# Two attention layers and two expert layers in one kernel: bias vectors, weights, query and key parts, edge rows and x come in by another order of transfers

**Profiler page.** One profiled execution on the slowest core, in us unless ns is written; L12 is line 12 of the kernel. 1 busy time (PEld: TensorE's weight loads), 2 busy tenths in 40 slices (PEclk: granted clock), 3 DMA queues, 4 the chain that ended last, 5 costly groups with the idle time before them and its releaser, 6 DMA issues. The chain is left out here.

```text
span 1503.0 us, 28124 instructions
## 1 busy us (share of the span) xinstructions
PE 1163.0 (77%) x9830; PEld 712.9 (47%) x9830; DVE 1021.0 (68%) x3410; ACT 832.9 (55%) x1652; POOL 659.5 (44%) x789
## 2 busy tenths in 40 slices
PE   1388998989884779979336788898898725999983
PEld 0134444444443657858212344444444323887862
DVE  5488888888614846747369778888974155676773
ACT  2127777766552756747222566677656314776861
POOL 3113456454113377720256644434511126773276
PEclk9999999999986889989755789999999755999996
DMA  4835545556003116886255324443320043888423
GB/s 122 138 65 139 138 127 147 137 135 152 33 16 114 41 43 207 242 169 202 76 112 117 94 52 89 103 103 82 84 44 24 8 154 52 248 260 209 154 65 93
DMA packets 120776, 172.44 MB, mean 115 GB/s; under 512 B 23350, under 2 KB 90486, under 8 KB 117366
## 3 DMA queue, kind: packets, MB, share of 16 engines
q1 hardware_dynamic: 109500, 149.40, 37.0%
q0 software_dynamic: 9984, 20.47, 7.7%
q10 hardware_dynamic: 1152, 0.79, 0.3%
HBM read 111.82 MB, written 58.77 MB: 114 GB/s over the span
## 5 line engine op out<-in xcount | busy, mean ns | idle before, releaser
L930 DVE CUSTOM_DVE_ANT_0 a_row_ps<-a_row_ps,a_rowbias 128x512 f32<-128x512 f32 (+3 forms) x512 | 233.8, 524 | 51.4 <-PE a_row_ps L694 33.1
L930 DVE CUSTOM_DVE_ANT_0 m_row_ps<-m_row_ps,m_rowmask 128x512 f32<-128x512 f32 (+3 forms) x512 | 233.8, 524 | 40.5 <-PE m_row_ps L694 40.2
L806 ACT ACTIVATE m_prob<-m_col_ps 128x512 f32<-128x512 f32 (+1 forms) x384 | 174.5, 529 | 93.0 <-PE m_col_ps L314 92.9
L806 ACT ACTIVATE a_prob<-a_col_ps 128x512 f32<-128x512 f32 (+1 forms) x384 | 174.5, 529 | 85.2 <-PE a_col_ps L269 85.0
L694 PE MATMUL a_row_ps<-a_ks,a_qs 64*128 64x512 bf16 (+3 forms) x512 | 126.0, 331 | 53.7 <-DVE a_rowmax L930 28.7
L694 PE MATMUL m_row_ps<-m_ks,m_qs 64*128 64x512 bf16 (+3 forms) x512 | 129.3, 337 | 46.0 <-DVE m_rowmax L930 27.0
L688 PE MATMUL m_col_ps<-m_qs,m_ks 64*128 64x512 bf16 (+3 forms) x512 | 119.8, 319 | 28.3 <-ACT m_prob L806 19.2
L1620 DVE TENSOR_TENSOR f_hl<-f_hid,f_hh 128x512 fp32r<-128x512 f32 x124 | 92.4, 769 | 66.1 <-ACT f_hh L1451 64.5
L688 PE MATMUL a_col_ps<-a_qs,a_ks 64*128 64x512 bf16 (+3 forms) x512 | 115.4, 313 | 22.6 <-ACT a_prob L806 14.3
L1620 DVE TENSOR_TENSOR g_hl<-g_hid,g_hh 128x512 fp32r<-128x512 f32 x124 | 83.4, 694 | 45.2 <-ACT g_hh L1451 43.3
L1250 POOL DMA_INDIRECT f_xg<-x_rows,f_index x92 | 90.7, 986 | 38.7 <-issue 26.8
(11 more groups left out here) (399 smaller groups left out, 2948.9 us busy)
## 6 DMA issues: line engine op xcount, KB each, us to landing
f_w<-w_halves SPq DMA_DIRECT2D x46, 512.0 KB
g_w<-w_halves SPq DMA_DIRECT2D x46, 512.0 KB, 4.8
qk_parts<-a_qkp SPq DMA_DIRECT2D x96, 128.0 KB, 2.3
qk_parts<-m_qkp SPq DMA_DIRECT2D x96, 128.0 KB
w_halves<-a_pair SPq DMA_DIRECT2D x18, 512.0 KB, 3.4
a_qs<-qk_parts SPq DMA_DIRECT2D x16, 384.0 KB
a_ks<-qk_parts SPq DMA_DIRECT2D x16, 384.0 KB
m_qs<-qk_parts SPq DMA_DIRECT2D x16, 384.0 KB
```

What stands on the lines that cost most here:

```text
L806: nc.scalar.activation(prob[h % NPB][:, SEQ * i:SEQ * i + width], col_ps[i][:, 0:width], ACT.Exp).then_inc(s["exp_done"], 1)
L930: ins = nc.vector.tensor_tensor_reduce(row_ps[i][:, col:col + width], row_ps[i][:, col:col + width], bias, 1.0, MASK, ALU.add, ALU.max, ro ...
```

**Old kernel.**

| | before |
|---|---|
| median of 3 runs | 1512.77 us (1510.51 to 1513.0) |
| time of the profiled execution | 1505.37 us |
| its span | 1503.0 us |
| its granted TensorE clock, mean | 0.886 |
| busy share PE, DVE, ACT, POOL | 77%, 68%, 55%, 44% |
| first and last row maximum of layer a | 60.8 and 405.0 us |
| first and last row maximum of layer m | 777.9 and 1145.0 us |
| DMA moved | 172.44 MB, mean 115 GB/s |

**Computes.**

```python
x = x + attn_a(_layernorm(x))   # causal, 16 heads of 8, a learned bias by distance, softmax
x = x + ffn(_layernorm(x))      # 8 experts, top 2 by a gate, plus one shared expert, hidden 512
x = x + attn_b(_layernorm(x))   # causal, 16 heads of 8, scaled scores, softmax
x = x + ffn(_layernorm(x))
# attn_a
sim = jnp.einsum('bhid,bhjd->bhij', q, k)
rp_bucket = _rel_pos_bucket_causal(n)
sim = sim + jnp.transpose(rel_emb[rp_bucket], (2, 0, 1)) * SCALE + causal
out = jnp.einsum('bhij,bhjd->bhid', softmax(sim), v)
```

**Modification.** Weights and biases of a layer get tiles of their own for the whole kernel: those of layer a are loaded by ScalarE's queue in the block of the constants, those of layer m during expert layer f. rel_emb and its one-hot table are loaded in the first block by SyncE and have their own tile; the look-up is TensorE's first work in the layer, the vectors are made on VectorE between the statistics and the norm of batch 0, and the row vector is stored and spread first, the key vectors after the loads of q and k. Each of the three parts of q and k is stored once in place of once per term (6 stores a batch in place of 12), and loaded by runs of terms (3 for q and 3 for k per half in place of 1 and 1; the first batch loads parts 0 and 1 for all heads as soon as they are written). The rows at the edges of qs and ks come from a constant input, not from two memsets on VectorE and four broadcast loads; zeros are a constant input too. x is loaded by batches in place of batch 0 and the rest.

```diff
+RUNS = [[(0, 0, 1, 3), (3, 1, 1, 2), (5, 2, 1, 1)], [(5, 0, 1, 1), (3, 0, 2, 1), (0, 0, 3, 1)]]
-HALF_DMAS = 3
+HALF_DMAS = 7
...
+class Weights:
+    def load(self, sp, w):
+        self.sets += 1
+        for n in ("wq", "wk", "wv", "wo"):
+            sp.dma_start(self.of[n][:], w[n]).then_inc(self.loaded, 16)
+        sp.dma_start(self.bias_q[:], w["bq"].unsqueeze(1)).then_inc(self.loaded, 16)
+        sp.dma_start(self.bias_k[:], w["bk"].unsqueeze(1)).then_inc(self.loaded, 16)
+        sp.dma_start(self.bias_v[:], w["bv"].partition_broadcast(P)).then_inc(self.loaded, 16)
+        sp.dma_start(self.bias_o[:], w["bo"].partition_broadcast(P)).then_inc(self.loaded, 16)
...
     @block.sync
     def _(sp):
-        for sem, blocks in zip(loaded, (slice(0, KB), slice(KB, NBLK))):
-            sp.dma_start(resid[:, blocks, :], rows[:, blocks, :]).then_inc(sem, 16)
-        sp.dma_start(gate.w[:], gate.given[0]).then_inc(gate.loaded, 16)
-        sp.dma_start(gate.b[:], gate.given[1].partition_broadcast(P)).then_inc(gate.loaded, 16)
+        sp.dma_start(resid[:, 0:KB, :], rows[:, 0:KB, :]).then_inc(loaded[0], 16)
+        relative.load(sp)
+
+    @block.scalar
+    def _(act):
+        held.load(act, w)
...
     def spread_rows(self, sp):
+        sp.wait_ge(self.s["row_vec_ready"], 1)
+        self.store(sp, 3, "row_stored")
+        sp.wait_ge(self.s["row_stored"], 16)
         self.spread(sp, 3, self.rowbias, 0, P, 2 * P, 2 * P, "row_spread")

     def spread_keys(self, sp):
+        sp.wait_ge(self.s["vec_ready"], 1)
+        for t in range(3):
+            self.store(sp, t, "stored")
+        sp.wait_ge(self.s["stored"], 48)
         for t in range(3):
             self.spread(sp, t, self.keybias, TILE * t, TILE, 0, NEAR, "key_spread")
...
             def store_parts(m, par, which, part):
                 sp.wait_ge(s[f"part_{'qk'[which]}"], m * 3 + part + 1)
-                for t, used in enumerate((QPARTS, KPARTS)[which]):
-                    if used == part:
-                        sp.dma_start(scratch[par, which, t].rearrange("d h n -> h d n"),
-                                     qkp[which][:, part]).then_inc(s[f"{'qk'[which]}_written"], 16)
+                sp.dma_start(scratch[par, which, part].rearrange("d h n -> h d n"),
+                             qkp[which][:, part]).then_inc(s[f"{'qk'[which]}_written{part}"], 16)
+
+            def load_run(m, par, which, run, heads, half):
+                term, part, parts, repeats = RUNS[which][run]
+                for p in range(part, part + parts):
+                    sp.wait_ge(s[f"{'qk'[which]}_written{p}"], (m + 1) * 16)
+                dst = (qs, ks)[which][ROWG * par + HD * term:ROWG * par + HD * (term + parts * repeats), heads, :]
+                of = scratch[par, which, part:part + parts, :, heads, :]
+                if repeats > 1:
+                    of = of.broadcast_to([repeats, HD, heads.stop - heads.start, SEQ])
+                else:
+                    of = of.rearrange("t d h n -> (t d) h n")
+                sp.dma_start(dst, of).then_inc(s[f"half{half}_loaded{par}"], 16)

             def load_half(m, par, half):
                 heads = slice(HH * half, HH * (half + 1))
-                for which, dst in enumerate((qs, ks)):
-                    sp.wait_ge(s[f"{'qk'[which]}_written"], (m + 1) * 16 * TERMS)
-                    of = scratch[par, which, :, :, heads, :].rearrange("t d h n -> (t d) (h n)")
-                    sp.dma_start(dst[ROWG * par:ROWG * par + TERMS * HD, heads, :], of).then_inc(s[f"half{half}_loaded{par}"], 16)
+                for run in range(PARTS):
+                    for which in range(2):
+                        load_run(m, par, which, run, heads, half)
...
-                if 0 <= like + 2 < NB:
+                if like == -2:
+                    tables.spread_rows(sp)
+                    for part in range(PARTS):
+                        for which in range(2):
+                            store_parts(0, par, which, part)
+                        if part > 0:
+                            for which in range(2):
+                                load_run(0, par, which, part - 1, slice(0, H), 0)
+                    for half in range(2):
+                        for which in range(2):
+                            load_run(0, par, which, PARTS - 1, slice(HH * half, HH * (half + 1)), half)
+                    load_edges(1)
+                    tables.spread_keys(sp)
+                    if loaded:
+                        for n in range(2, NB):
+                            load_x(sp, n)
+                        sp.dma_start(gate.w[:], gate.given[0]).then_inc(gate.loaded, 16)
+                        sp.dma_start(gate.b[:], gate.given[1].partition_broadcast(P)).then_inc(gate.loaded, 16)
+                elif 0 <= like + 2 < NB:
...
-                    if like == -2 and h == 2:
-                        tables.look_up(pe)
+            tables.look_up(pe)
             run(step)
...
                     mix(like + 2)
                     norm_stats(b + 2)
+                    if like == -2:
+                        tables.make_vectors(dve)
                     norm(b + 2)
...
                     if like == -2 and h == 0:
-                        nc.vector.memset(ks[:].bitcast(F32), TWO_ONES).then_inc(s["k_set"], 1)
-                        nc.vector.memset(qs[:].bitcast(F32), 0.0).then_inc(s["q_set"], 1)
+                        tables.make_parts(dve)
```

More of the change, by code:

```diff
@@ L48 @@
 KPARTS = [0, 1, 2, 0, 1, 0]
-TERMS = len(QPARTS)
+TERMS, PARTS = len(QPARTS), 3
+RUNS = [[(0, 0, 1, 3), (3, 1, 1, 2), (5, 2, 1, 1)], [(5, 0, 1, 1), (3, 0, 2, 1), (0, 0, 3, 1)]]
 ROWG = P // 2
-HALF_DMAS = 3
+HALF_DMAS = 7
 MROW = TERMS * HD
@@ L114, in __init__, with sb, ready, load @@
         self.loaded = ctx.enter_context(nc.semaphore("gate_loaded"))
-def load_constants(nc, ctx, x, resid, ident, identb, half_power, loaded, gate):
+class Weights:
+    def __init__(self, nc, ctx):
+        def sb(name, shape):
+            return ctx.enter_context(nc.sbuf_tensor("held_" + name, shape, F32))
+        self.of = {n: sb(n, [P, D]) for n in ("wq", "wk", "wv", "wo")}
+        self.bias_q, self.bias_k = sb("bias_q", [P, 1]), sb("bias_k", [P, 1])
+        self.bias_v, self.bias_o = sb("bias_v", [P, D]), sb("bias_o", [P, D])
+        self.loaded, self.sets = ctx.enter_context(nc.semaphore("held_loaded")), 0
+    def load(self, sp, w):
[6 more added lines that the diff above has]
+        sp.dma_start(self.bias_o[:], w["bo"].partition_broadcast(P)).then_inc(self.loaded, 16)
+    def ready(self, eng):
+        eng.wait_ge(self.loaded, 128 * self.sets)
+class RelativeInput:
+    def __init__(self, nc, ctx, rel_emb, onehot):
+        tile = ctx.enter_context(nc.sbuf_tensor("relative_in", [BUCKETS, H + 2 * NV], F32))
+        self.given = rel_emb, onehot
+        self.rel, self.hot = tile[:, 0:H], tile[:, H:].rearrange("b (t n) -> b t n", t=2)
+        self.loaded = ctx.enter_context(nc.semaphore("relative_loaded"))
+    def load(self, sp):
+        sp.dma_start(self.rel, self.given[0]).then_inc(self.loaded, 16)
+        sp.dma_start(self.hot, self.given[1].rearrange("t b n -> b t n")).then_inc(self.loaded, 16)
+def load_constants(nc, ctx, x, resid, ident, identb, half_power, loaded, gate, held, w, relative):
     c = Core(nc, ctx, "init")
@@ L155, with __init__ @@
     COPIES = 16
-    def __init__(self, nc, c, given, psum, room, identb):
+    def __init__(self, nc, c, given, psum, identb):
         self.nc, self.identb = nc, identb
-        self.rel_emb, self.onehot, self.corner, self.scratch = given
+        self.input, self.scratch = given
         self.keybias = c.sb("keybias", [P, H, NEAR], BF16)
@@ L162, in __init__, with store @@
         self.rowbias = c.sb("rowbias", [P, H, SEQ], BF16)
[L164 to L168, removed]
+        self.far = c.sb("far", [H, 1])
+        self.vec = c.sb("vec", [H, 2, NV])
+        self.parts = c.sb("parts", [H, 4, NV], BF16)
         self.up, self.down = psum
[L170 to L179, removed]
+        names = "vec_full vec_chain vec_ready row_vec_ready stored row_stored row_spread key_spread far_zeroed spare_zeroed"
+        self.s, self.done = {n: c.sem(n) for n in names.split()}, 0
+    def store(self, sp, t, sem):
         dst = self.scratch.rearrange("t h c n -> h t c n")
[L181 to L184, removed]
+        sp.dma_start(dst[:, t], self.parts[:, t, :].unsqueeze(1).broadcast_to([H, self.COPIES, NV])).then_inc(self.s[sem], 16)
     def spread(self, sp, t, tile, first, count, at, width, sem):
@@ L194, in spread_rows, with zero_rows @@
     def spread_rows(self, sp):
+        sp.wait_ge(self.s["row_vec_ready"], 1)
+        self.store(sp, 3, "row_stored")
+        sp.wait_ge(self.s["row_stored"], 16)
         self.spread(sp, 3, self.rowbias, 0, P, 2 * P, 2 * P, "row_spread")
     def spread_keys(self, sp):
+        sp.wait_ge(self.s["vec_ready"], 1)
+        for t in range(3):
```

(135 more changed lines are left out.)

13 lines of the change are left out of this document (3 added, 10 removed).

**Estimate beforehand.** The prediction took a chain of transfers, not an engine, as the limit where both attention layers run in. Gains of 26 us in layer a and 2 us in layer m took 1512.77 to about 1485 us, range 1476 to 1497 us.

**After the run.** New time over old: 1.0133, so slower.

The kernel after takes 1531.34 us (median of 4 runs, 1524.54 to 1533.8) against 1511.64 us before: the ratio is 1.0133, with a 95% interval of 1.0103 to 1.0163. It became slower by about 20 us, where 1485 us had been forecast.

What follows compares the result with a forecast made beforehand.

Steps and rivals of the forecast that it cites:

- the loads that ended at 50.01 us should end near 33 us: Start of layer a: q and k loads end near 33 us, with six stores replacing twelve and the memsets gone.
- the first store, put at 18.5 us: Start of layer a: the first store of a part moves from 22.27 to about 18.5 us.
- The first row maximum of layer a was put at 34 us: Start of layer a: first row maximum at 34 us, about 26 us earlier; crowded transfers could make that 20.
- gains about 2 us: Start of layer m: without the memsets VectorE's mix starts some 2 us sooner, so the 777.88 us maximum gains about 2 us.
- should keep their pace: fewer bytes are stored, transfers there are ahead of need: Expert layers and steady batches of the attention layers: pace unchanged, adding nothing to the 28 us sum.
- The strongest way to the other side is SyncE's order: eight more load issues per batch: Steady batches: issues of about 0.4 us could add 3 us to each of 14, 42 us, ending at 1527 us; slower 0.04.

**Why the prediction was wrong.**

The main cause of the slowdown (1511.64 to 1531.34 us) is the shape of the new loads. A part of q that several terms use is stored once and loaded by one transfer whose outermost dimension is the number of copies, 3 or 2 (the loads of k have 8, 16 and 24 rows outermost). Such a transfer goes slowly, as if served by few of the 16 DMA engines: while layer m stands still, the profile shows a DMA share of 0.19, the work of 3.0 engines, at 70 GB/s, and while layer a does, 0.15 and 0.20. No stretch singles out a load of 2 copies. With the old stores and wide loads of 48 rows put back into the changed kernel it takes 1491.07 us, 40 us less. The new stores and loads alone, put into the kernel before, cost 24 us (1532.85 us against 1508.74 us beside it). Cutting the 48 rows of those wide loads into 3 groups of 16 by nothing but an unused row behind each group took 1491.07 us to 1645.21 us, and the share fell to 0.19 there too.

The Trainium skill has the rule, in "DMA: Bandwidth & Descriptors", section "Why a DMA increments its semaphore by 16 and not by 1": a transfer runs on the largest number of engines, at most 16, that divides the slowest dimension (other than 1) of both sides. By that rule, 3 copies give 3 engines and 48 rows give 16; the trace agrees, with the share of 0.19 for the 3 copies and 1.05 with 178 GB/s for the loads of 48 rows.

- **The failed step: "the loads that ended at 50.01 us should end near 33 us".** The sum had a gain for fewer stores and an earlier issue and no price for the new shape of the loads. In the kernel after, TensorE got them at 53.14 us, 20.1 us later than forecast. With the loads of 48 rows in the same kernel, and twelve stores, it got them at 38.83 us: 14.3 us of the miss are the new loads, 5.8 us the rest (the first store, put at 18.5 us, was issued at 20.68 us). The first row maximum of layer a was put at 34 us; it came at 53.91 us, and at 39.59 us with wide loads.
- **Layer m, where the first maximum "gains about 2 us".** It lost: from the last expert row of f to the first row maximum it took 64.4 us in place of 49.7 us. The prediction had VectorE's order as the limit there, which it nearly was before (VectorE waited only 1.13 us for the products). In the kernel after it waited 8.81 us for the gathered rows that the mix needs, issued by another engine, and then 11.10 us for the products. With wide loads the stretch took 47.6 us: the 2 us that were forecast.
- **The steady batches "should keep their pace: fewer bytes are stored, transfers there are ahead of need".** The bytes fell, from 172.44 to 160.93 MB, and the row maxima took 4.3 us more in layer a and 9.4 us more in layer m. Of the latter one wait of 9.6 us for the load of the maxima, which follows two half loads and the gathers, is the most. With wide loads the longest such wait is 1.5 us, and layer m's row maxima took 365.0 us, 1.9 us less than before. In layer a the 4.3 us can't be laid on the loads: with wide loads in the changed kernel its row maxima took longer still, 353.4 us.
- **"The strongest way to the other side is SyncE's order: eight more load issues per batch"**. The side was named, the mechanism was not, and six fewer stores per batch were left out against the eight loads; that its 1527 us lie near the measured 1531.34 us is luck. With one load per copy there are three more issues in each half and the kernel is 20.7 us faster than after (1510.6 us). With all stores of the first batch issued ahead of its loads, SyncE has finished issuing 9 us earlier and the time stays (1534.73 us).
- **What was right.** The weights on a second queue, the row vector first, the rows at the edges without memsets: with wide loads these bring 21 us to the first row maximum of layer a (26 had been forecast) and the kernel to 1491.07 us, ratio 0.9898 to before. In its profile the row maxima of layer a then take 353.4 us in place of 344.0 us, so 9.4 us of the 21 are given back. The trace shows 6.1 us of that in one wait of TensorE for the first batch's maxima; no run here isolates the rest.
- **What adds up and what doesn't.** The new loads cost 24 us in the kernel before and 40 us in the kernel after, by the profiled spans 20.2 and 38.1 us. Up to the last row maximum of layer a the two costs are the same, 9.2 us (405.4 to 414.6 us with the loads put into the kernel before, 393.6 to 402.8 us between wide and new loads in the changed kernel). The difference lies in layer m: from the last expert row of f to the last row maximum the loads add 13.5 us in the kernel before (416.6 to 430.1 us) and 28.1 us in the changed kernel (412.6 to 440.7 us). There, in the changed kernel, the new loads are issued before the last gather and the gathered rows come late; in the kernel before they are issued after it, and the mix waits 1.36 us. No run moves the gathers alone, so this is a likely reason and not a shown one. One load per copy, 8 rows each, still leaves 20 us to the wide loads. VectorE then waits 12.70 us for the gathered rows in layer m and only 0.60 us more for the products, so the q and k loads alone don't set the pace there. No run tells how much of those 20 us is the width, how much the 9 issues per half in place of 2, and how much the gathers.

**What to carry to other kernels.**

Before replacing stores by a repeated read, look at the outermost dimension of the transfer on both sides. Here the share and rate fell to 0.19 and 59 to 70 GB/s with 3 copies or 3 groups outermost, where loads of 48 rows ran at 178 GB/s. In a profile, look for stretches where no engine works and the DMA share is low: here such a stretch meant loads of a narrow shape, not a DMA system at its limit. A wait of the issuing engine for a store beside such a load can be a consequence: moving the store forward bought nothing here. Look also at what other queues issue behind such loads: the gathered rows came 9 us and more after their last issue when narrow loads were issued before it, and within 2 us when the loads came after it.

**What the runs showed of the hardware.**

The rate of a load followed from how its dimensions were written, not from its size: with two loads of 48 rows per half, in pieces of 8 KB, the kernel took 1491.07 us as 48 rows outermost and 1645.21 us as 3 groups of 16. At a DMA share of 0.19 the engines moved 70 GB/s in the kernel after and 59 GB/s with the groups; if that is three engines, 23 and 20 GB/s each, where wide loads ran at 178 GB/s together (11 GB/s each of 16).

Transfers of another queue come late when narrow loads are issued before them. The rows whose last gather GpSimd had issued by 760.57 us were only there at 769.62 us, 9 us later; with one load per copy it was 12.9 us (issued by 759.25, there at 772.18 us), and with all stores of the first batch ahead of its loads 16.3 us (764.45 and 780.79 us). In the kernel before, where the loads come after the gathers, it was 1.6 us (issued by 768.08, there at 769.64 us):

```profile
767.14 0.94 POOL L653 DMA_INDIRECT m_yg<-y_rows,slotu  x1 [0.30 <-issue]
```

Narrow loads issued after the gathers did no harm to them: 1.6 us with the new loads alone in the kernel before (774.91 and 776.50 us), 2.0 us with the groups of 16 (845.93 and 847.89 us). No run issues wide loads before the gathers, so what part the narrow shape has in the delay is open.
